# Cross-attention and gated attention on one core: the second batch's scores, the residual copies, the second norm and the last unit's denominators in another order

## The chip, the core and the metric

The kernel runs on one core of one Trainium2 chip. The metric is the device time of one execution in microseconds (us); the time of a kernel is the median of its runs. The engines are named as in the profile: PE (TensorE), with its weight loads apart as PEld, DVE (VectorE), ACT (ScalarE), POOL (GpSimd) and SP (SyncE, which here only issues DMAs).

## The reference, cut to what matters

```python
x = x + xattn(layernorm(x), ctx, ctx)      # x: 2 x 1024 x 256, ctx: 2 x 64 x 256
x = x + ffn(layernorm(x))
# xattn: q = ln Wq + bq, k = ctx Wk + bk, v = ctx Wv + bv; softmax(q k) v
# ffn, 8 heads of 64:
s = sigmoid(x Ws); keep the 3 largest of the 8 heads of each token, others 0
q = x Wq; k, v = x Wkv
out_h = softmax(q_h k_h / 8) v_h           # 1024 x 1024 scores for each head and batch
result = sum over h of (out_h Wo_h + bo_h) * score_h
```

All data is float32.

## The kernel before

The 2048 tokens are 16 tiles of 128 (`g` from 0 to 15; batch 0 has tiles 0 to 7). A unit `u` of the second attention is one head of one batch, and there are 16 (`U`), the two batches in turn. Each engine has a program written out by hand; the programs meet only at semaphores, and an instruction that waits holds all behind it on its engine.

**Cross-attention.** Wq and the keys are folded into `foldT`, so `scores1(b)` on PE makes the scores of a batch from the transposed input `xnT` alone, into one half of `psM`. DVE's `shifted_scores1(b)` scales them, adds the bias, takes the maximum and subtracts it (`sub1_done`); ACT's `exp1(b)` follows, DVE's `weights1(b)` inverts the sums, PE's `turn_prob(b)` transposes, ACT's `keep_probT(b)` copies the result out, and PE's `out1(b)` multiplies by the values, two tiles at a time. For tiles 0 to 3 DVE adds the output to the residual `x_sb` from PSUM. For tiles 4 to 15 ACT copies it, scaled, into `xn` (`keep_cross(g)`) and POOL adds it to `x_sb`. `keep_busy(n, dst)` is n transposes of the identity that nobody reads.

**Second norm.** DVE takes the statistics of each tile (`row_stats`, `variances`), ACT's `std(2)` the square root, for which ACT needs another function table (`load_table`), DVE inverts (`invert_std(2)`, `shifts(2)`). ACT norms the even tiles of batch 0, DVE the odd ones (`norm(g)`). PE's `turn_xn(k)` transposes two tiles, ACT's `keep_xT_hi(k)` keeps the rounded part, DVE's `keep_xT_lo(k)` the rest. `project(0, half)` waits for `keep_xT_lo` of `k` = 2 and 3; from there PE goes through values, gate logits, maxima and the units.

**Bias split.** POOL splits `bo` into two parts (`bo_st`), which only the last projection reads.

**Units.** For each of 8 key tiles `t` PE makes the scores (`score_tile`, six products, then `less_max`, two), ACT the exponential (`exp_tile`), and POOL sums the tiles into `acc` (`add_probs`; for the last unit DVE does, `add_last`). `pv_tile` multiplies by the values into `psO`. `denominators(u)` sums `acc` over the partitions on PE, ACT's `keep_den` copies it, SP moves it (`weigh` on SP), DVE inverts and weighs it (`weigh` on DVE), SP spreads it to `wide` through DRAM, DVE's `scale_o`, ACT's `keep_o_hi` and DVE's `keep_o_lo` make the two parts that `project_out` reads. In the last unit (u = 15) the denominators of unit 14 and the ends of units 13 and 14 are fitted between the key tiles, ACT also splits `wo` in four pieces (`split_wo_hi`, DVE's `split_wo`), and `project_out(0)` does heads 0 to 6 ahead of the last four `pv_tile` and head 7 behind them (it waits `o_done` 15, which is `keep_o_lo(14)`).

Of the kernel before, what the change touches and what calls it, by code (L numbers as in the profile page):

```python
# [5 lines left out]
P = 128  # L6
F32 = mybir.dt.float32
F32R = mybir.dt.float32r
ALU = mybir.AluOpType
ACT = mybir.ActivationFunctionType  # L10
# [6 lines left out]
def build(nc, x, x_t, ctx_t, wq1, bq1, wk1_t, bk1, wv1_t, bv1, wq2, wkv2, ws2, wo2, bo2, out):  # L17
# [5 lines left out]
    NT = T // P  # L23
    G = B * NT
    U = B * H
# [27 lines left out]
    with ExitStack() as top:  # L53
# [102 lines left out]
        def bank(n):  # L156

            return psS[:, n // 2, (n % 2) * HALF:(n % 2 + 1) * HALF]
# [15 lines left out]

        def den_bank(w):

            return bank(0) if w < U - 2 else unit_half(psO, w // (U - 1))

        def qk_bank(z, half):

# [136 lines left out]
        def unit_half(src, half):  # L317

            return src[:, half * HALF:(half + 1) * HALF]
# [149 lines left out]
        def _(pool):  # L469
# [60 lines left out]
            pool.wait_ge(wv_split, 1)  # L530
            nc.gpsimd.tensor_tensor(wv_lo[:, :, :], wv_raw[:, :, :], wv_hi[:, :, :], ALU.subtract).then_inc(wv_split, 1)

            pool.wait_ge(bo_landed, 16 * 16)
            nc.gpsimd.tensor_copy(bo_st[:, :, :], bo_raw[:, :, :]).then_inc(bo_split, 1)
            pool.wait_ge(bo_split, 1)
# [1 line left out]
                low = slice(half * DH + DH // 2, (half + 1) * DH)  # L537
                nc.gpsimd.tensor_tensor(bo_st[low, :, :], bo_raw[low, :, :], bo_st[low, :, :], ALU.subtract).then_inc(bo_split, 1)
            pool.wait_ge(bo_split, 3)
            for g in range(NT // 2, G):  # L540
                pool.wait_ge(cross_kept, g - NT // 2 + 1)
                nc.gpsimd.tensor_tensor(x_sb[:, g, :], x_sb[:, g, :], xn[:, g, :], ALU.add).then_inc(x1b_done, 1)
            for r in range(G // 4):
                store_v(r)

# [16 lines left out]
        def _(act):  # L562
# [8 lines left out]
            def load_table(function):  # L571

                n = next(tables)
                act.activation(spare[:, n:n + 1], zero[:, :], function)
# [8 lines left out]
            def std(n):  # L583

                act.wait_ge(eps_added, n + 1)
                part = rstd[:, (n % B) * NT:(n % B + 1) * NT]
                act.activation(part, part, ACT.Sqrt).then_inc(std_done, 1)

            def norm(g):

                act.wait_ge(shift_done, g // NT + 1)
                act.activation(xn[:, g, :], x_sb[:, g, :], ACT.Identity, bias=shift[:, g:g + 1],
                               scale=rstd[:, g:g + 1]).then_inc(xn2_done, 1)

            def keep_xT_hi(k):
                act.wait_ge(xn_turned, k + 1)
                act.copy(xT_hi[:, :, 2 * k * P:(2 * k + 2) * P].rearrange("p c (g q) -> p g c q", q=P),
                         turned_bank(k).rearrange("p (g c q) -> p g c q", g=2, c=CC)).then_inc(xT_hi_kept, 1)
# [5 lines left out]
            def keep_probT(b):  # L604
                act.wait_ge(prob1_turned, b + 1)
                act.copy(probT[:, b, :], bank(b)).then_inc(probT_kept, 1)
# [48 lines left out]
            spread_v1(1)  # L655
            keep_probT(0)
            exp1(1)
            load_table(ACT.Sqrt)
            for g in range(NT // 2, NT):
                keep_cross(g)  # L660
            keep_probT(1)
            std(2)
            norm(0)
            norm(2)
            keep_xT_hi(0)
            norm(4)
            keep_xT_hi(1)
            norm(6)
            keep_xT_hi(2)
            keep_xT_hi(3)  # L670
            for g in range(NT, NT + 4):
# [91 lines left out]
            for u in range(U):  # L763
                if u:
                    keep_o_raw(u - 1)
                for t in range(NT):
                    exp_tile(NT * u + t)
                    if u == U - 1 and t < 4:
                        split_wo_hi(t)
                    if t == 2 and u == U - 1:  # L770
                        keep_den(u - 1)
                    if t == 4 and u == U - 1:
                        keep_o_hi(u - 2)
                    if t == 5 and u == U - 1:
                        keep_o_hi(u - 1)
                if u + 2 < U:
                    for half in range(NH):
                        keep_hi(u + 2, half)
                if u + 1 < U:
                    keep_max(u + 1)  # L780
                if 0 < u < U - 1:
                    keep_den(u - 1)
                if 1 < u < U - 1:
                    keep_o_hi(u - 2)
# [6 lines left out]
        def _(dve):  # L791
# [26 lines left out]
            def norm(g):  # L818
                dve.tensor_scalar(xn[:, g, :], x_sb[:, g, :], mean_var[:, g, 0:1], rstd[:, g:g + 1],
                                  ALU.subtract, ALU.mult).then_inc(xn2b_done, 1)  # L820
# [71 lines left out]
            weights1(1)  # L892
            invert_std(2)
            shifts(2)
            norm(1)
            norm(3)
            keep_xT_lo(0)
            norm(5)
            keep_xT_lo(1)
            norm(7)  # L900
            keep_xT_lo(2)
            keep_xT_lo(3)

# [150 lines left out]
            for t in range(NT):  # L1054
                if t:
                    add_last(t)
                if t < 4:
                    split_wo(t)
                if t == 3:
                    scale_o(U - 3)  # L1060
                    weigh(U - 2)
                if t == 4:
                    keep_o_lo(U - 3)
                if t == 5:
                    scale_o(U - 2)
                if t == 6:
                    keep_o_lo(U - 2)

            def finish_pair(k):
# [20 lines left out]
        def _(pe):  # L1090
# [81 lines left out]
            for cc in range(CC):  # L1172
                pe.matmul(psO[:, HALF:HALF + C], ctxT[:, cc, :], wvT[:, cc, :], start=(cc == 0), stop=False)
            pe.matmul(psO[:, HALF:HALF + C], ones_row[:, :], bv_sb[:, :], start=False, stop=True).then_inc(v1_done, 1)
            keep_busy(15, bank(3)[:, 0:P])
            pe.wait_ge(xT_in[1], 16)
            scores1(1, range(NT // 2))
            turn_prob(0)
            scores1(1, range(NT // 2, NT))
            pe.wait_ge(v1_spread, 2 * B)  # L1180
            out1(0)
            turn_prob(1)
            out1(1)
            pe.wait_ge(sub1_done, 1)
            keep_busy(12, psM[:, 0:P])
            for k in range(4):
                turn_xn(k)

# [170 lines left out]
            def pv_tile(u, t):  # L1359

                if t == 0:
                    pe.wait_ge(v_fetched[u % NS], 16 * (u // NS + 1))

                    if u < U - 1:
                        pe.wait_ge(max_found, found(u + 1, NT - 1))
                    else:
                        pe.wait_ge(den_kept, u)
                pe.wait_ge(exp_done, NT * u + t + 1)
                for half in range(NH):
                    mm = pe.matmul(unit_half(psO, 0)[rows(half), :], v_raw[u % NS][:, t, :],  # L1370
                                   unit_half(prob[:, (NT * u + t) % NPB, :], half), start=(t == 0), stop=(t == NT - 1))
                mm.then_inc(pv_done, 1)

            def denominators(u):

                if u < U - 1:
                    pe.wait_ge(sum_done, (NT - 1) * (u + 1))
                else:
                    pe.wait_ge(last_summed, NT - 1)
                if u < U - 2:  # L1380

                    pe.wait_ge(exp_done, NT * (u + 2) - 1)
                elif u < U - 1:

                    pe.wait_ge(o_raw_kept, u + 1)
                for part in range(ND):
                    mm = pe.matmul(den_bank(u)[part * DW:(part + 1) * DW, 0:T // ND], ones[:, :],  # L1387
                                   acc[:, u % 2, part * T // ND:(part + 1) * T // ND], start=True, stop=True)
                mm.then_inc(den_done, 1)
# [19 lines left out]
            for u in range(U):  # L1409
                for t in range(NT):  # L1410
                    if u + 1 < U:
                        max_pair(u + 1, t)
                    score_tile(u, t)
                    less_max(u, t)
                    if u == U - 1 and t == 1:
                        denominators(u - 1)
                    if u == U - 1 and t == 4:
                        for k in range(4):
                            pv_tile(u, k)
                if u + 2 < U:  # L1420
                    if (u + 2) % B == 0:
                        pe.wait_ge(wqk_split, 2 * ((u + 2) // B + 1))
                    for half in range(NH):
                        pe.wait_ge(max_found, found(u + 1, NT - 2 + half))
                        project(u + 2, half)
                if u + 1 < U:
                    turn_max(u + 1)
                    if u:
                        denominators(u - 1)
                else:  # L1430

                    pe.wait_ge(wo_split, 4)
                    pe.wait_ge(max_kept, U)
                    pe.wait_ge(o_done, U - 3)
                    project_out(0, range(H - 1))
                for k in range(0 if u + 1 < U else 4, NT if u + 1 < U else NT - 2):
                    pv_tile(u, k)
# [47 lines left out]
```

## Time and profile before

| | |
|---|---|
| median of 3 runs | 431.88 us (430.67 to 431.91) |
| profiled execution, device time | 433.66 us |
| its span, first to last instruction | 431.9 us |
| mean granted TensorE clock | 0.988 of full |
| PE busy | 416.8 us (97%) |
| POOL busy | 298.8 us (69%) |
| DVE busy | 292.2 us (68%) |
| ACT busy | 214.6 us (50%) |

The rows below are of the profiled execution; their times count from the start of its span. A row of a timeline gives the start, the time from the first start to the last end, the engine, the line, the operation and how many there were; in brackets stands how long the engine had been idle and what released it. Matmuls overlap, so the pitch between starts tells their cost.

### The profile page before, as it was taken

The numbers are of one execution on the slowest core, as the hardware profiler recorded it, in microseconds if no ns is written. First come the engines' busy times: TensorE is split into PE (matmuls) and PEld (weight loads), VectorE is DVE, ScalarE is ACT, GpSimd is POOL, SyncE is SP. The second block draws the span as 40 slices with busy tenths as digits, with TensorE's granted clock in tenths as the row PEclk, the third lists the DMA queues.
The fourth block names the chain that finished last, engine by engine and source line by source line (L and its number), as shares of the span: only waits on it lengthen the run. The fifth ranks groups of instructions, "written<-read, shape, count | busy, mean of one in ns | idle before, by whom it ended". The sixth has DMA issues, their size and how long they took to land.

```text
span 431.9 us, 7518 instructions
## 1 busy us (share of the span) xinstructions
PE 416.8 (97%) x2888; PEld 265.1 (61%) x2888; DVE 292.2 (68%) x416; ACT 214.6 (50%) x303; POOL 298.8 (69%) x163
## 2 busy tenths in 40 slices
PE   8977999999999999999999999999999999989996
PEld 7866766774655556464747465655656474635696
DVE  4875586783657769695959595776869595947532
ACT  1345573473636556373727373645546382835300
POOL 2190601387989799979997997999799979780000
PEclk9998999999999999999999999999999999998999
DMA  8800333683131213212221323131221212500532
GB/s 277 278 19 2 98 97 109 184 290 77 26 92 28 76 34 86 50 50 50 68 51 49 76 56 88 27 87 32 73 47 54 51 50 50 124 26 22 202 123 99
DMA packets 30373, 36.48 MB, mean 84 GB/s; under 512 B 13441, under 2 KB 19970, under 8 KB 29954
## 3 DMA queue, kind: packets, MB, share of 16 engines
q1 hardware_dynamic: 27936, 31.09, 25.5%
q0 software_dynamic: 1152, 4.19, 3.2%
q10 hardware_dynamic: 1250, 0.72, 0.6%
q8 instruction: 23, 0.38, 0.3%
q14 instruction: 12, 0.10, 0.1%
HBM read 18.95 MB, written 8.52 MB: 64 GB/s over the span
## 4 chain that ended last, share of the span: by engine, by line
PE 86%; POOL 4%; ACT 3%; DMA 3%; DVE 2%; issue 1%; POOLq 1%; SPq 0%; DVEq 0%; ACTq 0%
PE psO L1370 24%; PE psS L1344 19%; PE psS L1355 7%; PE psM L1194 6%; PE psO L1194 5%; PE psM L1227 4%; POOL acc L510 3%; PE psO L1227 3%; PE psS L1404 3%; PE psS L1255 3%; PE psM L1404 2%; PE psS L1145 2%; PE psS L1387 2%; DMA bv_sb<-in_L_xattn_bv_dram 2%; PE psS L1138 1%; DMA max_rows<-max_turn 1%
## 5 line engine op out<-in xcount | busy, mean ns | idle before, releaser
L510 POOL TENSOR_TENSOR acc<-acc,prob 128x1024 f32<-128x1024 f32 x90 | 222.1, 2468 | 13.2 <-POOL acc L510 0.5
L730 ACT ACTIVATE prob<-psS 128x1024 f32<-128x1024 f32 x128 | 131.4, 1028 | 30.0 <-PE psS L1355 16.3
L1370 PE MATMUL psO<-prob,v_raw 128*64 128x512 f32 x512 | 113.6, 595 | 0.0
L925 DVE TENSOR_REDUCE row_max<-psM 128x2 f32<-128x1024 f32 x60 | 73.6, 1226 | 23.0 <-PE psM L1227 23.0
L1370 PEld LDWEIGHTS psO<-prob,v_raw 128*64 128x64 f32 x512 | 35.3, 137 | 70.2 <-issue 69.2
L925 DVE TENSOR_REDUCE row_max<-psO 128x2 f32<-128x1024 f32 x60 | 73.6, 1227 | 0.6 <-PE psO L1227 0.6
L752 ACT COPY o_raw<-psO 128x512 f32<-128x512 f32 x16 | 9.4, 588 | 94.5 <-PE psO L1370 94.5
L1355 PE MATMUL psS<-max_rows,minus 64*128 64x512 f32 x256 | 51.2, 393 | 0.4 <-DMA max_rows<-max_turn 0.4
L1344 PE MATMUL psS<-qk_hi 64*128 64x512 f32 x128 | 51.1, 399 | 0.2 <-ACT prob L730 0.2
L1344 PE MATMUL psS<-qk_hi,k_hi 64*128 64x512 f32 x128 | 51.1, 399 | 0.0
L1344 PE MATMUL psS<-qk_hi,k_lo 64*128 64x512 f32 x128 | 50.5, 394 | 0.0
L1344 PE MATMUL psS<-qk_hi,qk_lo 64*128 64x512 f32 x128 | 50.5, 394 | 0.0
L1344 PE MATMUL psS<-qk_lo,qk_hi 64*128 64x512 f32 x128 | 50.4, 394 | 0.0
L1344 PE MATMUL psS<-qk_lo,k_hi 64*128 64x512 f32 x128 | 50.4, 394 | 0.0
L510 POOL TENSOR_TENSOR acc<-prob 128x1024 f32<-128x1024 f32 x15 | 36.0, 2402 | 18.3 <-ACT prob L730 17.8
L1008 DVE RECIPROCAL rden<-den 64x16 f32<-64x16 f32 x16 | 3.9, 244 | 50.3 <-DMA den<-den_sb 50.3
L1344 PEld LDWEIGHTS psS<-qk_hi 64*128 64x128 f32 x128 | 23.6, 184 | 11.5 <-ACT prob L730 10.3
L1227 PE MATMUL psM<-qk_hi 64*128 64x512 f32 x68 | 29.0, 427 | 0.0
L1227 PE MATMUL psM<-k_hi,qk_hi 64*128 64x512 f32 x68 | 29.0, 426 | 0.0
L1355 PEld LDWEIGHTS psS<-max_rows,minus 64*128 64x128 f32 x256 | 24.7, 187 | 6.1 <-issue 0.8
L1344 PEld LDWEIGHTS psS<-qk_hi,k_hi 64*128 64x128 f32 x128 | 23.6, 184 | 6.6 <-ACT prob L730 4.5
L1020 DVE TENSOR_TENSOR o_raw<-o_raw,wide 128x512 f32<-128x512 f32 x16 | 25.4, 1590 | 1.9 <-DMA wide<-weight_d 1.9
(192 smaller groups left out, 780.0 us busy)
## 6 DMA issues: line engine op xcount, KB each, us to landing
k_hi<-qk_hi SPq DMA_DIRECT2D x32, 128.0 KB, 2.2
k_lo<-qk_lo SPq DMA_DIRECT2D x32, 128.0 KB, 2.3
v_d<-xnT POOLq DMA_DIRECT2D x8, 512.0 KB, 4.0
v_raw<-v_d SPq DMA_DIRECT2D x16, 256.0 KB, 3.2
wide<-weight_d SPq DMA_DIRECT2D x32, 128.0 KB, 2.9
x_sb<-in_x_dram SPq DMA_DIRECT2D x4, 512.0 KB, 8.0
xnT<-in_x_t_dram SPq DMA_DIRECT2D x2, 1024.0 KB, 10.9
base_d<-x_sb SPq DMA_DIRECT2D x1, 2048.0 KB, 8.9
```

Source lines behind the costliest of these rows:

```text
L510: nc.gpsimd.tensor_tensor(acc[:, u % 2, :], *ins, ALU.add).then_inc(sum_done, 1)
L730: act.activation(prob[:, s % NPB, :], psS[:, s % 2, :], ACT.Exp, scale=SCALE).then_inc(exp_done, 1)
L752: act.copy(o_raw[:, w % 2, :], unit_half(psO, 0)).then_inc(o_raw_kept, 1)
L925: dve.reduce_max(row_max[:, :, tile, half], max_bank(p)[:, :].rearrange("p (g k) -> p g k", g=NH), AX.X).then_inc(max_found, 1)
L1020: dve.tensor_tensor(o_raw[:, w % 2, :], o_raw[:, w % 2, :], wide[:, :], ALU.mult).then_inc(o_scaled, 1)
L1194: mm = pe.matmul(qk_bank(z, half), w[:, cc, half * DH:half * DH + P], xT[:, cc, b * T + half * HALF:b * T + (half + 1) * HALF], start=(n = ...
L1227: mm = pe.matmul(unit_half(psM if v == 0 else max_bank(p), g), qk_hi[s][rows(g), g, t * P:(t + 1) * P], keys_of(qk_hi, k_hi, s, g, half), ...
L1255: mm = pe.matmul(bank(g % 4), xT[:, cc, g * P:(g + 1) * P], w[:, cc, :], start=(n == 0 and cc == 0), stop=(n == 2 and cc == CC - 1))
L1344: pe.matmul(unit_half(psS[:, n % 2, :], g), keys_of(*keys, s, g, half)[:, view], queries[s][rows(g), g, :], start=(term == 0), stop=False)
L1355: mm = pe.matmul(unit_half(psS[:, n % 2, :], g), minus[rows(g), :], max_rows[u % 2][rows(g), :], start=False, stop=True)
L1370: mm = pe.matmul(unit_half(psO, 0)[rows(half), :], v_raw[u % NS][:, t, :], unit_half(prob[:, (NT * u + t) % NPB, :], half), start=(t == 0) ...
L1404: mm = pe.matmul(final_bank(FINAL_AT[k], half), o[rows(half), b, h, t * P:(t + 1) * P], w[rows(half), h, :], start=False, stop=(h == H - 1 ...
```

## The change

On PE, `scores1(1)` for all 8 tiles follows the value product at once, without the 15 `keep_busy` ahead of it and without `turn_prob(0)` between its halves; `keep_busy` of 10 and of 5 stand ahead of and behind `out1(1)` in place of 12 behind it. ACT does `keep_cross(4..7)` and `keep_probT(1)` ahead of the table load, and all four norms ahead of the first `keep_xT_hi`; DVE does its four norms ahead of the first `keep_xT_lo`. POOL adds tiles 4 to 7 ahead of the bias split. In the last unit PE makes unit 14's denominators after key tile 4 in place of 1, into `psM` in place of `psO`, and the copies, weights and scalings of units 13 and 14 move later on ACT and DVE.

```diff
-            return bank(0) if w < U - 2 else unit_half(psO, w // (U - 1))
+            return bank(0) if w < U - 2 else unit_half(psM, 0) if w < U - 1 else unit_half(psO, 1)
...
 # POOL
+            def add_cross(g):
+                pool.wait_ge(cross_kept, g - NT // 2 + 1)
+                nc.gpsimd.tensor_tensor(x_sb[:, g, :], x_sb[:, g, :], xn[:, g, :], ALU.add).then_inc(x1b_done, 1)
+
+            for g in range(NT // 2, NT):
+                add_cross(g)
             pool.wait_ge(bo_landed, 16 * 16)
             nc.gpsimd.tensor_copy(bo_st[:, :, :], bo_raw[:, :, :]).then_inc(bo_split, 1)
...
-            for g in range(NT // 2, G):
-                pool.wait_ge(cross_kept, g - NT // 2 + 1)
-                nc.gpsimd.tensor_tensor(x_sb[:, g, :], x_sb[:, g, :], xn[:, g, :], ALU.add).then_inc(x1b_done, 1)
+            for g in range(NT, G):
+                add_cross(g)
...
 # ACT
             exp1(1)
-            load_table(ACT.Sqrt)
             for g in range(NT // 2, NT):
                 keep_cross(g)
             keep_probT(1)
+            load_table(ACT.Sqrt)
             std(2)
             norm(0)
             norm(2)
+            norm(4)
             keep_xT_hi(0)
-            norm(4)
+            norm(6)
             keep_xT_hi(1)
-            norm(6)
             keep_xT_hi(2)
...
-                    if t == 2 and u == U - 1:
+                    if t == 4 and u == U - 1:
                         keep_den(u - 1)
-                    if t == 4 and u == U - 1:
                         keep_o_hi(u - 2)
-                    if t == 5 and u == U - 1:
+                    if t == 7 and u == U - 1:
                         keep_o_hi(u - 1)
...
 # DVE
-            norm(1)
-            norm(3)
+            for g in range(1, NT, 2):
+                norm(g)
             keep_xT_lo(0)
-            norm(5)
             keep_xT_lo(1)
-            norm(7)
             keep_xT_lo(2)
...
                 if t == 3:
                     scale_o(U - 3)
-                    weigh(U - 2)
                 if t == 4:
                     keep_o_lo(U - 3)
-                if t == 5:
+                    weigh(U - 2)
+                if t == 7:
                     scale_o(U - 2)
-                if t == 6:
                     keep_o_lo(U - 2)
...
 # PE
-            keep_busy(15, bank(3)[:, 0:P])
             pe.wait_ge(xT_in[1], 16)
-            scores1(1, range(NT // 2))
+            scores1(1, range(NT))
             turn_prob(0)
-            scores1(1, range(NT // 2, NT))
             pe.wait_ge(v1_spread, 2 * B)
             out1(0)
             turn_prob(1)
+            pe.wait_ge(sub1_done, 1)
+            keep_busy(10, psM[:, 0:P])
             out1(1)
-            pe.wait_ge(sub1_done, 1)
-            keep_busy(12, psM[:, 0:P])
+            keep_busy(5, psM[:, 0:P])
...
-                        pe.wait_ge(den_kept, u)
+                        pe.wait_ge(o_raw_kept, u)
...
-                    pe.wait_ge(o_raw_kept, u + 1)
+                    pe.wait_ge(max_kept, U)
...
-                    if u == U - 1 and t == 1:
+                    if u == U - 1 and t == 4:
                         denominators(u - 1)
-                    if u == U - 1 and t == 4:
                         for k in range(4):
                             pv_tile(u, k)
...
                     pe.wait_ge(wo_split, 4)
-                    pe.wait_ge(max_kept, U)
+                    pe.wait_ge(den_kept, U - 1)
```

## Rows read from the trace of the kernel before

**Rows 1.** Timeline of PE, 0 to 62 us.

```profile
11.66 3.75 PE L1123 MATMUL psM<-foldT,xnT 128*128 128x64 f32 x32 [0.18 <-ACT fold_b L640]
16.20 1.13 PE L1173 MATMUL psO<-wvT,ctxT 128*128 128x256 f32 x4 [0.79 <-DMA bv_sb<-in_L_xattn_bv_dram]
17.89 1.86 PE L1145 MATMUL psS<-ident 128*128 128x128 f32 x15
23.49 1.95 PE L1138 MATMUL psS<-v,probT 128*128 128x256 f32 x8
...
30.74 3.61 PE L1138 MATMUL psS<-v,probT 128*128 128x256 f32 x8 [2.79 <-ACT probT L606]
37.30 1.04 PE L1106 MATMUL psS<-ident,xn 128*128 128x128 f32 x8
...
41.79 1.19 PE L1194 MATMUL psM<-xT_hi,wqk_hi 128*128 128x512 f32 x2 [0.47 <-DVE xT_lo L847]
```

**Rows 2.** Stretches: busy us by engine, granted clock (1.00 is full), DMA.

```profile
2.00:7.40 5.40, 5.40 (x28) 5.40 (x28) 1.76 (x3) 1.49 (x2) 1.82 (x6) 1.00 1.02 307
31.00:34.00 3.00, 3.00 (x8) 2.34 (x8) 2.42 (x13) 0.21 (x1) 1.17 (x2) 0.50 0.00 0
41.50:44.00 2.50, 2.21 (x5) 1.83 (x6) 1.42 (x4) 1.91 (x5) 1.61 (x3) 0.50 0.03 7
```

**Rows 3.** Timeline of PE, 365 to 432 us.

```profile
387.83 0.64 PE L1387 MATMUL psO<-acc,ones 128*32 128x256 f32 x8 [1.80 <-POOL acc L510]
...
406.16 0.39 PE L1404 MATMUL psM<-wo_hi,o_hi 64*128 64x256 f32 x2
```

**Rows 4.** The tile `xnT`: its DMAs, and their times from issue to landing.

```profile
L392 SPq DMA_DIRECT2D xnT<-in_x_t_dram x2: 507/1580/2652, 2.3 to 4.0; - x2
...
DMA to landing us min/median/max: 8.5/10.9/13.2
```

**Rows 5.** Timeline of DVE, 10 to 75 us.

```profile
21.85 0.20 DVE L842 RECIPROCAL rsum<-sum 128x8 f32<-128x8 f32 x1
23.69 0.70 DVE L827 TENSOR_TENSOR psM<-psM,rstd 128x512 f32<-128x512 f32 x1 [1.64 <-PE psM L1123]
...
32.20 0.43 DVE L794 BATCH_NORM_STATS2 stats<-x_sb 128x6 f32<-128x256 f32 x1 [0.26 <-POOL x_sb L542]
```

**Rows 6.** Timeline of ACT, 10 to 75 us.

```profile
26.61 0.63 ACT L602 ACTIVATE prob<-prob 128x512 f32<-128x512 f32 x1 [4.07 <-DVE prob L834]
27.26 1.28 ACT L574 ACT_TABLE_LOAD   x1
...
28.66 1.55 ACT L611 ACTIVATE xn<-psO,rsum 128x256 f32<-128x256 f32 x4
...
34.51 1.09 ACT L592 ACTIVATE xn<-x_sb,shift,rstd 128x256 f32<-128x256 f32 x2 [0.88 <-DVE shift L815]
```

**Rows 7.** Timeline of POOL, 10 to 75 us.

```profile
26.02 0.60 POOL L534 CAST bo_st<-bo_raw 128x512 fp32r<-128x512 f32 x1
...
29.40 2.77 POOL L542 TENSOR_TENSOR x_sb<-x_sb,xn 128x256 f32<-128x256 f32 x4
```

**Rows 8.** Chain of waits: start, length, engine, tile and line.

```profile
366.45 0.69 PE psS L1344 x6
...
389.69 1.28 PE psS L1344 x6
```

**Rows 9.** Timeline of ACT, 375 to 432 us.

```profile
386.08 0.61 ACT L736 CAST wo_hi<-wo_raw 128x512 fp32r<-128x512 f32 x1
386.59 1.03 ACT L730 ACTIVATE prob<-psS 128x1024 f32<-128x1024 f32 x1
387.50 0.62 ACT L736 CAST wo_hi<-wo_raw 128x512 fp32r<-128x512 f32 x1
```

**Rows 10.** Timeline of DVE, 375 to 432 us.

```profile
395.14 0.17 DVE L1014 TENSOR_TENSOR weight<-rden,gate 64x16 f32<-64x16 f32 x1
...
400.61 0.69 DVE L1020 TENSOR_TENSOR o_raw<-o_raw,wide 128x512 f32<-128x512 f32 x1 [0.57 <-DMA wide<-weight_d]
```

## The prediction

> **What bounds the kernel now.** I read the page first (PE is busy 97% of the span), then the chain of waits, then the timelines of each engine over the two stretches that the diff touches, and at last the granted clock there. From the first projection at 41.79 us to the end, the chain is PE nearly throughout, so whatever PE saves before 41.79, or loses and regains in the last unit, reaches the end. The changed stretches hold the two places where PE stands or crawls.
>
> Early: PE begins the second batch's `out1` at 30.74 after standing 2.79 us for ACT's `keep_probT(1)` [rows 1]. ACT had that copy behind the table load and four `keep_cross` [rows 6]. When PE resumes, its granted clock is 0.50, the 1.2 GHz level, and the first eight `out1` matmuls take 3.61 us where the same eight took 1.95 at full clock [rows 1, 2]. So the transposes of the normed tiles start only at 37.30, though ACT's first norm began at 34.51 [rows 1, 6]. After further short stands the clock is 0.50 again as the first projection starts [rows 2].
>
> Late: in unit 15 PE stands 1.80 us before unit 14's denominators, because POOL is still summing that unit [rows 3]. After it the clock falls for a while: six score matmuls take 1.28 us against 0.69 [rows 8].
>
> **Early part, step by step.** The 15 fillers from 17.89 go, so `scores1(1)` can start there if its input has landed: the second half of `xnT` was issued at 4.0 and took 13.2, so it is there at 17.2 [rows 1, 4]. The eight tiles take 3.75 as the first batch did, to 21.7 [rows 1]. DVE is free after the reciprocal at 22.05 and starts `shifted_scores1(1)` there and not at 23.69: 1.6 us earlier [rows 5]. If the input came only as late as the old start of the scores, most of these 1.6 us would be lost; that is the lower bound of this term, and I take the landing row. `turn_prob(0)` now follows at 21.7, and `out1(0)` can start near 23.0 rather than 23.49 [rows 1], which DVE does not feel, since its first residual add comes at 24.9.
>
> `exp1(1)`, 26.61 before, is over at 25.6. `out1(0)` takes about 3.7 us, to 26.7; ACT's four `keep_cross` (pitch 0.39) follow its last two pairs and end at 27.5, and `keep_probT(1)`, a copy of about 0.6, at 28.1 instead of 30.7 [rows 1, 6]. PE meanwhile does `turn_prob(1)` (to 27.3) and ten fillers (1.2 us at the pitch of the fifteen), so it goes into `out1(1)` at 28.5 without a long stand, at full clock: 3.7 us, to 32.2, and 0.6 for five fillers [rows 1]. PE is ready for the first `turn_xn` at 32.8, against 37.30.
>
> The norms must be ready as well. POOL is free at 26.0 now that the bias split (26.02 to the first add at 29.40: 3.4 us) stands behind; its four adds, 0.69 each, follow the copies from 26.2 to 29.0 [rows 7]. DVE's four residual adds and statistics of tiles 0 to 3 end near 28.3, so its last statistics start at 29.3 instead of 32.20: 2.9 us [rows 5]. The table load comes at 28.1, takes 1.28 (1.4 with its first use), and is over at 29.6, hidden under DVE's statistics; `std(2)` wants it at 30.5, a cover of 0.9 [rows 6]. The norm starts at 34.51 − 2.9 = 31.6; four on ACT at 0.53 each end at 33.7 [rows 6]. Then `keep_xT_hi` at 0.49 each: the third ends at 35.2, its `keep_xT_lo` (0.7, behind two others) at 36.15, and PE starts the projection at about 36.3 instead of 41.79: **5.5 us** [rows 1, 5]. PE needs its four `turn_xn` (0.5 each from 32.8) by then and has them at 34.9. In the order of the change the first `keep_xT_hi` waits for all four ACT norms; in the old order the last norms would wait for PE, so I cost this at nothing.
>
> The Trainium skill, "ScalarE: Activation LUTs", section "What ACT_TABLE_LOAD costs", adds a drain of about 1380 ns to a load of 1283 ns. By this the load after `keep_probT(1)` would end only at 30.8, `std(2)` would wait 0.5 us, and the early gain would be 5.0. The trace agrees on the load and not on the drain: 1.28 us, straight behind `exp1(1)`, with a copy running at 28.66 [rows 6].
>
> The bias split now lies between POOL's adds of tiles 7 and 8, 29.0 to 32.4. The add of tile 8 needs ACT's copy of tile 8, behind the last `keep_xT_hi` at 35.7, so the cover is 3.7 us; nobody reads `bo_st` before the last unit. Past that cover each us would delay the second norm.
>
> What PE then does in the projection is the open size. The clock is 0.50 there for about as long as it was in `out1(1)`, whose eight matmuls lost 3.61 − 1.95 = 1.7 us by it; the projection loses an estimated 1.5 [rows 1, 2]. PE stands about 1.4 us before them in the new order. In this trace a stand of 2.79 and one of 1.80 were followed by the lower clock [rows 1, 2, 3, 8], one of 0.79 at 16.20 was not [rows 1]. So this lies between; I take the low clock again, no change, and keep 1.5 us more of gain for the range.
>
> **Last unit, step by step.** The denominators go from after key tile 1 to after key tile 4. POOL is done at 387.8 and PE would reach them at about 390.05, so the stand of **1.80 us** goes [rows 3]. The two tiles at low clock cost 4/3 × 1.28 = 1.71 each against 0.92, so **1.58** goes if the clock stays up [rows 8]. A new wait takes part of it: ACT now paces tiles 2 to 4, since each exponential (pitch 0.91) is followed by a quarter of `wo` (pitch 0.51): 1.42 per tile against PE's 0.92. PE stands about 0.3, 0.5 and 0.5, together **1.3** [rows 9]. Everything behind it on PE waits with it. Net: 1.80 + 1.58 − 1.3 = **2.1 us**.
>
> `keep_den(14)` moves behind the fifth exponential, to about 391.8; `project_out(0)` now waits for it, but PE is there only at 397.4, so the new bank costs nothing with 5 us of cover. DVE's `weigh(14)` comes behind `keep_o_lo(13)`, done at 396.3 and not 395.31. From there the weights took 5.3 us through DRAM to `wide` (400.6) [rows 10]; now 401.6. `scale_o(14)` (0.69), `keep_o_hi` (0.6) and `keep_o_lo` (0.7) end at 403.5 [rows 10]. PE wants them before head 7, at 406.16 − 2.1 = 404.1 [rows 3]: 0.6 us to spare. Past it, each us late is a us lost, with unit 15's denominators and all further projections queued behind. SP copies the residual back behind that spread, 1 us later than before, which only DVE's first final add feels.
>
> **Sum.** 5.5 + 2.1 = 7.6 us. On the profiled execution's own 433.66 us that gives 426.1; the median of the runs shown, 431.88, is 1.8 below it, and the same difference off the median gives **424.3 us**. What a measurement of this kernel can tell from no change is about 0.3%, 1.3 us.
>
> **Rivals.**
> *The projection runs at full clock.* The 1.4 us stand is followed by no drop: 1.5 us more, 422.8. For it: PE is busy without a long stand from 28.5. Against it: most of the last 2.7 us before the stand are transposes.
>
> *The ACT-paced tiles lower the clock.* PE's three stands of 0.3 to 0.5 us within 4 us may do what the one of 1.80 did. Then 1.5 us of the late gain goes again: 425.8.
>
> *The fillers do not hold the clock up.* Then `out1(1)` runs at 0.50 as before, 1.9 us longer, `turn_xn` starts at 34.7, the projection at about 37.6: 425.6. Against it: 28 fillers ran from 1.76 to 7.6 us at a granted 1.00 [rows 2]. The Trainium skill, "TensorE: Matmul & The Clock Gate", section "Part 4: PE-mode transpose", says that transposes do not count as PE-busy; by that rule this rival holds. The trace does not settle it, for the clock stood at 1.00 from the start.
>
> *The early chain moves little.* The input lands late or DVE's statistics stay the bound; the gain is then near 4 us in all: 427.9.
>
> *Slower: the last scaled unit arrives late.* `scale_o(14)` and its two successors hold `project_out(0)` from 404.1 on. To undo the whole gain, and 1.3 us more, `wide` would have to land 9.5 us after the 401.6 above; the row shows 5.3 us for the whole way [rows 10]. It would read 433.2.
>
> *Nothing.* PE's gain is given back at the first unit, where SP's `set_max(0)` and the store of the residual run: about 431.5.
>
> **How the numbers follow.** Forecast 0.42 (its own range 423.4 to 425.2), full clock in the projection 0.24, ACT-paced low clock 0.12, fillers 0.08, little early 0.08, nothing 0.03, slower 0.03. The range goes from 0.8 below the full-clock case, 422.0, to 427.0, which takes in the low-clock rivals and leaves out the upper part of the small-gain case, nothing and slower. Faster by over 0.3%: 0.94; within: 0.03; slower: 0.03.
>
> **What would show it.** After: `scores1(1)` on PE at 17.9 in one run of 32; DVE's second `shifted_scores1` at 22.1; `out1(1)` at 28.5 with granted clock 1.00; the first projection at 36.3; no stand of PE on POOL's sums in unit 15, but waits on ACT's exponentials; head 7 of `project_out(0)` some 7.6 us earlier in the span. I am wrong if the projection starts later than 37.5, if PE stands on `o_lo` before head 7, or if the clock is low in stretches that were at full level.

## The result

The changed kernel takes 0.984 of the time of the kernel before (95% interval 0.981 to 0.987): 425.4 to 427.2 us in the executions that the ratio compares, where 424.3 was forecast. Its other 7 executions of 13 had a mean granted clock of 0.973 to 0.988, took 432.0 to 436.5 us and are left out of the ratio; over all 13 the median is 431.96 us, against 432.70 for 13 of the kernel before.

The timeline of PE in a second trace of the changed kernel (span 423.9 us, mean granted clock 0.999), which answers to [rows 1]:

```profile
17.84 3.79 PE L1125 MATMUL psM<-foldT,xnT 128*128 128x64 f32 x32
...
27.99 1.99 PE L1140 MATMUL psS<-v,probT 128*128 128x256 f32 x8
...
36.89 0.70 PE L1195 MATMUL psM<-xT_hi,wqk_hi 128*128 128x512 f32 x2 [1.23 <-DVE xT_lo L852]
```

The stand of 2.79 us before the second `out1` is gone, `out1(1)` runs at full clock (1.99 us against 3.61), and the projection starts at 36.89 instead of 41.79: 4.9 us. The projection's twelve matmuls are at full clock too: the first value product follows at 39.77, where it was 45.95, and the lead is then 6.2 us. It is still 6.1 us at unit 14's `pv_tile` (370.80 against 376.90), so none of it is given back on the way.

DVE in the same trace, answering to [rows 5]:

```profile
21.97 0.67 DVE L832 TENSOR_TENSOR psM<-psM,rstd 128x512 f32<-128x512 f32 x1
...
30.13 0.89 DVE L808 TENSOR_SCALAR rstd<-mean_var 128x8 f32<-128x8 f32 x1
...
31.95 0.42 DVE L820 SCALAR_TENSOR_TENSOR shift<-mean_var,rstd 128x8 f32<-128x8 f32 x1
```

ACT, answering to [rows 6]:

```profile
27.35 0.59 ACT L612 COPY probT<-psS 128x512 f32<-128x512 f32 x1
27.96 1.28 ACT L580 ACT_TABLE_LOAD   x1
...
31.05 0.21 ACT L593 ACTIVATE rstd<-rstd 128x8 f32<-128x8 f32 x1 [1.60 <-DVE rstd L808]
32.40 1.58 ACT L598 ACTIVATE xn<-x_sb,shift,rstd 128x256 f32<-128x256 f32 x3 [1.14 <-DVE shift L820]
```

POOL, answering to [rows 7]:

```profile
29.73 2.61 POOL L545 TENSOR_TENSOR bo_st<-bo_raw,bo_st 32x512 fp32r<-32x512 f32 x2
```

One thing to see here: the epsilon add on DVE (`rstd<-mean_var`) takes 0.89 us and the shift 0.42, where each took 0.17 before. Both end as POOL's two halves of the bias split end (29.73 + 1.3 = 31.0, and 32.34). The trace of the kernel before has the epsilon add at 0.17 us, and it already held a hint: DVE's weighing of unit 13, while POOL summed, took 1.74 us, where that of unit 14, without POOL beside it, took 0.17 [rows 10]. DVE before:

```profile
33.21 0.17 DVE L803 TENSOR_SCALAR rstd<-mean_var 128x8 f32<-128x8 f32 x1
...
380.69 1.74 DVE L1014 TENSOR_TENSOR weight<-rden,gate 64x16 f32<-64x16 f32 x1
```

PE in the last unit, the same trace of the changed kernel, answering to [rows 3]:

```profile
370.80 7.09 PE L1371 MATMUL psO<-prob,v_raw 128*64 128x512 f32 x32
...
380.13 0.50 PE L1345 MATMUL psS<-qk_hi,k_hi 64*128 64x512 f32 x1 [0.20 <-ACT prob L736]
...
381.56 0.50 PE L1345 MATMUL psS<-qk_hi,k_hi 64*128 64x512 f32 x1 [0.22 <-ACT prob L736]
...
383.00 0.50 PE L1345 MATMUL psS<-qk_hi 64*128 64x512 f32 x1 [0.23 <-ACT prob L736]
...
384.14 0.64 PE L1388 MATMUL psM<-acc,ones 128*32 128x256 f32 x8
384.71 3.65 PE L1371 MATMUL psO<-prob,v_raw 128*64 128x512 f32 x16
...
398.17 0.39 PE L1405 MATMUL psM<-wo_hi,o_hi 64*128 64x256 f32 x2 [0.15 <-DVE o_lo L1029]
398.72 0.64 PE L1388 MATMUL psO<-acc,ones 128*32 128x256 f32 x8
```

and in the kernel before:

```profile
376.90 7.09 PE L1370 MATMUL psO<-prob,v_raw 128*64 128x512 f32 x32
...
388.40 0.49 PE L1344 MATMUL psS<-qk_hi,k_hi 64*128 64x512 f32 x1
...
392.93 3.65 PE L1370 MATMUL psO<-prob,v_raw 128*64 128x512 f32 x16
...
406.71 0.64 PE L1387 MATMUL psO<-acc,ones 128*32 128x256 f32 x8
```

PE no longer waits for POOL, but three times for ACT ahead of key tiles 2 to 4, and at head 7 for DVE. From the start of unit 14's `pv_tile` to unit 15's denominators it needs 370.80 to 398.72, 27.9 us; before it was 376.90 to 406.71, 29.8. So 6.1 us come from the early part and 1.9 from the last unit, 8.0 in all: 431.9 − 423.9. In the last unit 2.12 us are won up to unit 15's own first `pv_tile` (16.03 to 13.91 us from unit 14's), and 0.23 are given back behind it (13.78 to 14.01).

### The profile page after: what moved, and what is told of

It is laid out like the page before. It is cut to its first block, busy times and chain, and to the rows that moved or that the text cites. A ratio compares the mean times of both kernels' runs of the same rounds, so it can differ in the third digit from the quotient of the medians.

```text
span 432.4 us, 7494 instructions
## 1 busy us (share of the span) xinstructions
PE 419.8 (97%) x2876; PEld 266.5 (62%) x2876; DVE 292.7 (68%) x416; ACT 214.5 (50%) x303; POOL 298.9 (69%) x163
## 4 chain that ended last, share of the span: by engine, by line
PE 83%; DVE 7%; DMA 4%; ACT 3%; issue 1%; POOL 1%; SPq 1%; DVEq 0%; ACTq 0%; POOLq 0%
PE psO L1371 24%; PE psS L1345 18%; PE psS L1356 6%; PE psM L1195 6%; PE psO L1195 5%; PE psM L1228 4%; PE psO L1228 3%; PE psS L1405 3%; PE psS L1256 3%; DVE row_max L928 2%; DMA bv_sb<-in_L_xattn_bv_dram 2%; PE psS L1388 2%; PE psM L1125 2%; PE psM L1405 1%; PE psS L1147 1%
```

## The experiments

**The two halves, and the changed kernel again.** `early_only` has all of the change up to the second norm and the last unit as before; `late_only` the reverse; `after_again` is the changed kernel itself.

```diff
 # late_only: everything in front of the units as before; early_only: the reverse
+            return bank(0) if w < U - 2 else unit_half(psM, 0) if w < U - 1 else unit_half(psO, 1)
...
-                    if u == U - 1 and t == 1:
+                    if u == U - 1 and t == 4:
                         denominators(u - 1)
```

Expected of `after_again`: 

> The changed kernel once more, for its trace where the clock stays up. If the forecast's steps hold, the first projection starts near 36 us in the span and the span is about 424 us. If the early steps failed for another reason than the clock, the projection starts later than 37.5 us though the granted clock is 1.00 from 16 to 36 us.

Expected of `early_only`: 

> The early half of the change alone, the last unit as before. By the forecast's steps: 5.5 to 7 us less than before (about 425 to 426.5 us). By the rival in which the early chain moves little: 1 to 2 us less. The span from the first projection to the end is then that of before.

Expected of `late_only`: 

> The last unit's part of the change alone. By the forecast's steps: 2.1 us less than before (about 429.8 us), no stand of PE on POOL's sums in unit 15 and no low clock there. By the rival in which ACT's pace lowers the clock: 0.6 us less.

Measured: `after_again` 0.983 (0.978 to 0.988), the trace above. `early_only` 0.985 (0.979 to 0.991); in its trace the first projection starts at 36.62, so the early steps stand alone. `late_only` 0.998 (0.994 to 1.002): by the time alone it can't be told from nothing, and the 2.1 us expected do not show. By its trace the last unit needs 28.2 us from unit 14's `pv_tile` to unit 15's denominators (378.40 to 406.58), 1.6 less than before, and the three waits on ACT stand where they were forecast; but this `pv_tile` starts 1.5 us later than before (376.90), behind an early part that is the same program.

The old last unit behind an early part without low clock shows what the clock cost it, and what else holds it. PE in `early_only`:

```profile
370.51 7.09 PE L1372 MATMUL psO<-prob,v_raw 128*64 128x512 f32 x32
...
381.49 0.64 PE L1389 MATMUL psO<-acc,ones 128*32 128x256 f32 x8 [1.86 <-POOL acc L510]
382.06 0.50 PE L1346 MATMUL psS<-qk_hi,k_hi 64*128 64x512 f32 x1
...
384.38 0.49 PE L1346 MATMUL psS<-qk_hi 64*128 64x512 f32 x1 [0.20 <-ACT prob L735]
...
385.50 3.65 PE L1372 MATMUL psO<-prob,v_raw 128*64 128x512 f32 x16
...
397.54 2.00 PE L1372 MATMUL psO<-prob,v_raw 128*64 128x512 f32 x8 [0.43 <-ACT prob L735]
400.63 0.64 PE L1389 MATMUL psO<-acc,ones 128*32 128x256 f32 x8 [0.54 <-DVE acc L1042]
```

A stretch of the same trace (380 to 400 us; the granted clock is the third figure from the end), and DVE's weighing of unit 14 with the scaling that waits for it:

```profile
380.00:400.00 20.00, 17.68 (x138) 9.55 (x138) 14.03 (x17) 10.40 (x15) 1.43 (x1) 1.00 0.38 126
```

```profile
388.71 0.17 DVE L1017 TENSOR_TENSOR weight<-rden,gate 64x16 f32<-64x16 f32 x1
...
395.22 0.69 DVE L1023 TENSOR_TENSOR o_raw<-o_raw,wide 128x512 f32<-128x512 f32 x1 [2.59 <-DMA wide<-weight_d]
```

Here the clock is 1.00 throughout after a stand of 1.86. Key tiles 2 to 4 take 3.44 us (382.06 to 385.50), against 4.53 before with the low clock (388.40 to 392.93): the old order does win 1.1 us at full clock. Yet from unit 14's `pv_tile` to unit 15's denominators it takes 30.1 us (370.51 to 400.63), not less than the 29.8 of the kernel before, for behind key tile 4 it takes 15.1 us against 13.8. There PE stands 0.43 us for ACT's exponential and 0.54 for DVE's last sum. In the old order ACT's last two exponentials stand behind `keep_o_hi(14)`, which needs `wide`, and `wide` came 6.3 us after the weighing (388.88 to 395.22), where it was 5.3 in the trace before [rows 10]; in the other kept traces it is 5.8 to 6.5. In the new order `keep_o_hi(14)` stands behind the last exponential, and only head 7 has to wait for it. How much of these 1.3 us the old order loses in every execution, this one trace does not show.

**Fillers where they used to be.** The first trace of the changed kernel (span 432.4 us) holds the other kind of execution. PE and stretches:

```profile
17.14 1.83 PE L1175 MATMUL psO<-wvT,ctxT 128*128 128x256 f32 x4 [0.84 <-DMA bv_sb<-in_L_xattn_bv_dram]
...
20.05 7.09 PE L1125 MATMUL psM<-foldT,xnT 128*128 128x64 f32 x32
```

```profile
18.00:34.00 16.00, 15.23 (x53) 12.49 (x52) 8.80 (x18) 3.89 (x9) 6.46 (x6) 0.50 0.14 39
```

After the first batch's 64-column scores and a stand of 0.84 us the clock is at 0.50, the 1.2 GHz level, from 17.4 to 34.5 us. The second batch's scores take 7.09 instead of 3.79, and the projection starts at 45.45.

```diff
+            keep_busy(15, bank(3)[:, 0:P])
             pe.wait_ge(xT_in[1], 16)
             scores1(1, range(NT))
```

Expected of `fill15`: 

> The changed kernel with the 15 fillers put back ahead of the second batch's scores. The profiled execution of the changed kernel had a granted clock of 0.50 from 17.3 to 34.5 us, where the fillers used to be. If the fillers are what keeps the clock up there, every execution has a mean clock of at least 0.99 and lies within 2 us of 426 (PE's scores then end at 23.5 and hold up DVE by 1.4 us). If they have no part in it, about half of the executions have a mean clock of 0.98 and lie at 432 to 436, as without them.

Measured: neither. 4 of 12 executions have a mean clock of 1.00 (426.5 to 428.7 us), 8 have 0.988 to 0.992 (430.8 to 436.7). Ratio 0.990 (0.986 to 0.995). The timeline and stretches of `fill15`:

```profile
17.43 1.50 PE L1175 MATMUL psO<-wvT,ctxT 128*128 128x256 f32 x4 [1.21 <-DMA bv_sb<-in_L_xattn_bv_dram]
...
20.02 3.46 PE L1147 MATMUL psS<-ident 128*128 128x128 f32 x15
23.27 4.45 PE L1125 MATMUL psM<-foldT,xnT 128*128 128x64 f32 x32
```

```profile
19.00:24.00 5.00, 5.00 (x21) 4.35 (x22) 2.07 (x4) 2.10 (x5) 4.50 (x6) 0.50 0.26 62
25.00:35.00 10.00, 9.23 (x63) 8.30 (x63) 7.00 (x15) 4.31 (x8) 2.80 (x5) 1.00 0.00 1
```

The clock has fallen before these fillers begin, behind the same scores and a stand of 1.21 us. With them it is back before 25 us, about 7 us after it fell; without them it stayed low for 17. So the 15 fillers do not prevent the fall, they shorten it. The other executions fit this: the 8 low ones here have mean clocks of 0.988 to 0.992, while 14 of the 16 low ones without any of these fillers (counted below) have 0.984 or less. Whether the fall at 17 us also comes in the kernel before is not known: the two traces with its early part, `before` and `late_only`, do not have it.

**Fillers in the stand, and the bias split later.** Fillers where PE stands anyway, ahead of the value product, and after the first transposes; and POOL's split behind its last adds.

```diff
 # fillgap; fillmix has both of these
+            keep_busy(8, bank(3)[:, 0:P])
             pe.wait_ge(v1_landed, 32)
...
             turn_prob(0)
+            keep_busy(6, bank(3)[:, 0:P])
 # bias_later; fillmix_bias is fillmix with it
+            for g in range(NT, G):
+                add_cross(g)
             pool.wait_ge(bo_landed, 16 * 16)
...
-            for g in range(NT, G):
-                add_cross(g)
```

Expected of `fillgap`: 

> The changed kernel with 8 fillers while PE waits for the value weights, between the two rounds of 64-column scores. If the stand there is what lets the clock fall, at most 1 execution in 6 has a mean clock of 0.985 or less, and the time of the others is unchanged (the stand is 0.8 to 1.2 us long, the fillers 1.0). If the thin scores themselves do it, 2 in 5 or more have it still.

Expected of `fillmix`: 

> The changed kernel with one filler behind each tile of the first batch's scores, the 8 fillers in the stand and 6 behind the first transposes of the probabilities, 21 in all, none in front of work that DVE or ACT waits for at full clock. If thin work and stands together let the clock fall, no execution has a mean clock of 0.985 or less, and all lie within 2 us of 425.7. If fillers do not count, 2 in 5 or more have it.

Expected of `bias_later`: 

> The changed kernel with POOL's bias split behind the adds of tiles 8 to 15 instead of between those of tiles 7 and 8. In the trace of the changed kernel DVE's two small operations behind the variances take 0.89 and 0.42 us while POOL splits the bias, against 0.17 each before. If the split holds DVE up, both are back at 0.17, the first norm comes about 0.8 us earlier and the time falls by 0.7 to 0.8 us (about 0.2%) at the same granted clock. If the longer operations have another cause, they stay, and the time with them.

Expected of `fillmix_bias`: 

> Both of these together, as the version to beat the changed kernel: about 425 us, 0.7 us less than the changed kernel where that keeps its clock, and no execution above 428. If fillers do not count, the spread of the changed kernel (425 to 435) comes back.

`fillmix` as it ran holds the 8 and the 6 only, 14 in all: the one behind each tile stood outside the loop and came to nothing. Measured: `fillgap` 0.985 (0.980 to 0.990), one execution of 6 at a mean clock of 0.988 (431.7 us), the others 426.0 to 427.2 us. That one is its trace, and the stand has only moved: PE waits for the second half of `xnT`, behind the value product.

```profile
18.86 5.73 PE L1125 MATMUL psM<-foldT,xnT 128*128 128x64 f32 x32 [1.04 <-DMA xnT<-in_x_t_dram]
```

`fillmix` 0.986 (0.981 to 0.992), two of 6 at 0.987 and 0.992, so the "no execution" held only for 0.985, and these two (432.0 and 428.9 us) lie outside the 2 us as well. `bias_later` 0.983 (0.976 to 0.991) with 4 of 6 executions at 0.988 or less, as without fillers; its two at full clock took 424.6 and 424.9. `fillmix_bias` 0.981 (0.977 to 0.985): all 6 at full clock, 424.7 to 426.3.

What the bias split costs shows without the clock in it, between `fillmix` and `fillmix_bias`, both at 1.00. DVE in `fillmix`:

```profile
30.82 0.63 DVE L806 BATCH_NORM_AGGREGATE mean_var<-stats 128x2 f32<-128x6 f32 x8
31.48 0.88 DVE L808 TENSOR_SCALAR rstd<-mean_var 128x8 f32<-128x8 f32 x1
...
33.29 0.41 DVE L820 SCALAR_TENSOR_TENSOR shift<-mean_var,rstd 128x8 f32<-128x8 f32 x1
33.62 1.37 DVE L824 TENSOR_SCALAR xn<-x_sb,mean_var,rstd 128x256 f32<-128x256 f32 x4
```

and in `fillmix_bias`:

```profile
30.50 0.62 DVE L806 BATCH_NORM_AGGREGATE mean_var<-stats 128x2 f32<-128x6 f32 x8
31.16 0.17 DVE L808 TENSOR_SCALAR rstd<-mean_var 128x8 f32<-128x8 f32 x1
...
32.26 0.17 DVE L820 SCALAR_TENSOR_TENSOR shift<-mean_var,rstd 128x8 f32<-128x8 f32 x1
32.34 1.38 DVE L824 TENSOR_SCALAR xn<-x_sb,mean_var,rstd 128x256 f32<-128x256 f32 x4
```

From the variances to the first norm it is 2.80 us against 1.84: the split between the adds costs 0.96 us, (0.88 − 0.17) + (0.41 − 0.17) = 0.95 of it in the two operations. The means of the executions at full clock (0.998 and more) differ by 426.9 − 425.6 = 1.3.

**The weighing first, and fillers between the tiles.**

```diff
 # weigh_first, on fillmix_bias
                 if t == 4:
+                    weigh(U - 2)
                     keep_o_lo(U - 3)
-                    weigh(U - 2)
 # fill_tiles, on fillmix_bias: in scores1(0), behind each tile but the last
+                    if t < NT - 1:
+                        keep_busy(between, bank(3)[:, 0:P])
 # all_three: both
```

Expected of `weigh_first`: 

> The kernel of 14 fillers and the later bias split, and in the last unit DVE's weighing of unit 14 ahead of the low part of unit 13. In the changed kernel PE stands 0.15 us (0.51 in another trace) for DVE's low part of unit 14 before head 7. If the chain behind the weighing sets that, the weights are ready 0.6 us earlier, the stand is gone, and the time falls by 0.2 to 0.5 us. If ACT's exponentials set the pace there, nothing changes.

Expected of `fill_tiles`: 

> The kernel of 14 fillers and the later bias split, now with one filler between each two tiles of the first batch's scores (7 more, 0.8 us in work that DVE does not want before 17.5 us). If denser work there is what holds the clock, every execution has a mean clock of 0.99 or more and the time is the same (about 425.6). If they come too late for what waits, the time grows by up to 0.8 us.

Expected of `all_three`: 

> All of these together: about 425.2 us in every execution, that is 0.5 us less than the changed kernel where that keeps its clock, with no execution above 428.

Measured: `weigh_first` 0.979 (0.975 to 0.984), 424.6 to 425.9 us. PE's stand before head 7, in `fillmix_bias`:

```profile
394.52 3.65 PE L1375 MATMUL psO<-prob,v_raw 128*64 128x512 f32 x16
398.71 0.38 PE L1409 MATMUL psM<-wo_hi,o_hi 64*128 64x256 f32 x2 [0.54 <-DVE o_lo L1029]
399.26 0.64 PE L1392 MATMUL psO<-acc,ones 128*32 128x256 f32 x8
```

and in `weigh_first`, where head 7 follows without one:

```profile
393.44 3.65 PE L1375 MATMUL psO<-prob,v_raw 128*64 128x512 f32 x16
397.62 0.64 PE L1392 MATMUL psO<-acc,ones 128*32 128x256 f32 x8
```

From `pv_tile` to the denominators it is 4.18 us against 4.74: 0.56 less. The medians, 425.25 and 425.67, come from two chips and ranges that overlap, so the gain is shown by the traces and not by the times. `fill_tiles` 0.982 (0.977 to 0.987), 425.7 to 427.6, mean clock 0.995 or more; `all_three` 0.981 (0.976 to 0.986), 425.1 to 426.6, with a median of 425.9 and not the 425.2 expected. The 7 fillers between the tiles buy nothing that the 14 did not already have, and cost 0.7 by the medians on one chip (`all_three` 425.92, `weigh_first` 425.25). They do not keep every fall away either: the trace of `fill_tiles` has a short one ahead of the scores, at 0.50 from 12.0 to 14.5 us, behind a stand of 2.27 us.

Over all kernels with the change's early part and without fillers in the stand or ahead of the second scores, 16 of 31 executions had a mean clock below 0.995, all of them 0.988 or less; with the stand filled it was 1 of 6, with 14 or 21 fillers 2 of 30 (the two of `fillmix`). The last three kernels, 18 of the 30, had no kernel without fillers on their chip; on the chip of the four before, it was 4 of 6 without, 1 of 6 with 8 and 2 of 12 with 14. `weigh_first` has the lowest ratio: it beats the kernel before by 2.1%, and all its executions lie where only the better half of the changed kernel's do; its interval does not set it apart from `fillmix_bias`.

## Why the prediction was right or wrong

The early schedule was right almost to the row. `scores1(1)` at 17.9 (17.84), DVE at 22.05 (21.97), `out1(0)` near 23.0 (22.83), `keep_probT(1)` over at 28.1 (27.94), `out1(1)` at 28.5 (27.99) and at full clock, `turn_xn` at 32.8 (33.05).

**Step that failed, early:** "the bias split now lies between POOL's adds of tiles 7 and 8 ... the cover is 3.7 us", costed at nothing. POOL's cover was there, but the split runs while DVE does the small operations ahead of the second norm, and holds two of them up: `std(2)` came at 31.05 and not 30.5, the norm at 32.40 and not 31.6, the projection at 36.89 and not 36.3. That is 0.96 us by `fillmix` against `fillmix_bias`; without it the projection would have come before the forecast, as in `weigh_first`, which starts `scores1(1)` at 17.86 and the projection at 35.98. The Trainium skill, "GPSIMD Engine Reference", section "8. Key points", says that POOL shares its SBUF interfaces with VectorE, and names as what contends VectorE's instructions "in a 2-port perf mode or with two SBUF inputs". The trace agrees for two operations, 0.17 against 0.89 and 0.42, of which the shift has two inputs; which mode the epsilon add ran in, no run shows. The cost of an off-path step was looked for on its own engine only.

**The clock in the projection:** I took the low level again; it was the rival with full clock that came, behind a stand of 1.23 us. So the early part gave 4.9 instead of 5.5 up to the projection, and 1.3 more in it, 6.2 in all.

**Terms mis-sized, late:** the net 2.1 came, as 2.12 us from unit 14's `pv_tile` to unit 15's first (13.88 to 13.92 us in all eleven traces of the new order, 16.03 before), but two of its terms were too large and cancel. "The two tiles at low clock cost 4/3 × 1.28 = 1.71 each against 0.92, so 1.58 goes if the clock stays up": in `early_only` the old order at full clock takes 14.99 for this stretch (370.51 to 385.50), or 13.13 without its stand of 1.86, where before it was 16.03 − 1.80 = 14.23. So the clock was worth 1.10, as the old order too waits for ACT there (0.20 before key tile 4). The new wait on ACT, "together 1.3", is 13.91 − 13.13 = 0.78 on the same measure: 1.80 + 1.10 − 0.78 = 2.12. Its pace came as forecast: key tiles 2, 3 and 4 start 1.43 apart (380.13, 381.56, 383.00) where 1.42 was worked out. That both errors were near 0.5 is luck. The rival in which these waits lower the clock did not come: from 380 to 400 us it is 1.00 in the changed kernel's trace.

**The spare before head 7:** "0.6 us to spare" was none. The weights were ready 12.4 us after the start of key tile 0, as forecast (377.8 to 390.2), but `wide` came 5.8 us later and not 5.3, and PE stood 0.15 us, in the traces of `fillmix_bias` and `fill_tiles` 0.54 and 0.62, in `fillmix` 0.87. So PE does stand on `o_lo` before head 7, which the prediction had named as a sign of being wrong. `weigh_first` takes this away.

**The sum:** the profiled executions differ by 8.0 us where 7.6 was forecast, and that is near in part by luck: 0.6 less up to the projection, 1.3 more in it, 0.2 given back behind key tile 4. The last step, 1.8 us off for the distance of the median from the profiled execution, did not hold: the changed kernel's executions at full clock have a median of 425.6, not 424.3. Beside the experiments the kernel before took 433.3 to 436.0 us in the executions with a mean clock of 0.988, that of the profiled one, and 431.5 to 432.4 in 13 of 16 with 0.992 or more. So the 1.8 was, as far as these show, time at low clock, which the sum had already counted as gained.

**What I did not price:** the 15 fillers removed. I saw that PE would run on without them, and asked of the ten new ones whether they hold the clock; the reverse, that taking some away leaves a fall unmended, was not among the rivals. Half the executions fell, and lost about 9 us; by `fill15`, with falls of about 5 us (medians 431.8 and 426.7), the missing fillers are some 4 of these. The prediction's other sign for being wrong, low clock "in stretches that were at full level", came in these.

The fillers rival itself fell: `out1(1)` ran at full clock behind ten of them. I had said that the trace does not settle it, and misread its rows. PE before:

```profile
1.76 5.84 PE L1145 MATMUL psS<-ident 128*128 128x128 f32 x28 [1.76 <-POOL ones L477]
7.44 1.06 PE L1152 MATMUL psO<-ctxT,wkT 128*128 128x128 f32 x8
8.33 0.71 PE L1145 MATMUL psS<-ident 128*128 128x128 f32 x5
```

The 28 fillers go at 0.20 us each (1.76 to 7.44), near the 0.22 of the 15 at a granted 0.50 in `fill15`; the eight matmuls of the same size behind them go at 0.11, as 15 fillers do at 1.00 [rows 1]. So they did not run at the 1.00 that the stretch shows [rows 2], and the clock rose while PE did nothing but fillers. The Trainium skill, "TensorE: Matmul & The Clock Gate", section "Part 4: PE-mode transpose", says that the full clock does not engage for transposes, as they do not count as PE-busy in the same way. These rows differ, and so do `fill15`, where the clock rose behind 15 of them, and the 14 or 21 that took the low executions from 16 in 31 to 2 in 30; for this kernel the measurement decides. The drain that the Trainium skill, "ScalarE: Activation LUTs", section "What ACT_TABLE_LOAD costs", adds to a table load did not show either: load at 27.96, its first use at 29.25.

What stays open: why a given execution falls and the next doesn't. In the four traces with this fall it follows the 64-column scores and a stand behind them, and the stands vary with when DMAs land: PE waited 0.84 and 1.21 us for the value bias in two, 1.04 and 1.91 us for `xnT` in `fillgap` and `bias_later`, for neither in `after_again` and `early_only`, which kept their clock. So the landing of `xnT` at 17.2, from one trace, does not hold in every execution either: in three traces PE waited for it until about 18.9. But `fillmix` stood 0.88 us for the value bias and kept its clock, behind 8 fillers. And `fillgap` and `fillmix_bias`, which are the same program on PE up to there, stood alike for `xnT`, 1.04 and 1.02 us, both until 18.86, and only the first fell, at about 20.4, ahead of where the second has its other 6 fillers (22.92). So the landing and the stand do not decide alone; what else does was not tried.

## What to carry to other kernels

Moving work of POOL out of the way of its own queue can put it beside DVE's small operations on the critical chain; look at what DVE does in that very stretch, not only at POOL's next waiter. Before fillers are taken out, look for what comes ahead of them: a fall of the clock that they mend is not seen in a trace in which it did not happen, so compare the clocks of several executions. And a stretch at low clock gives back less than its price where another engine sets the pace in it: run the old order at full clock before you count that term, and compare it stretch by stretch, since a wait further on can hide what the clock gave. Where an engine's clock is in question, work out the pitch of its instructions and hold it against the clock column.

## What the runs showed of the hardware that was not expected

A DVE operation on 128x8 elements that takes 0.17 us took 0.73 to 0.89 beside POOL's subtraction on 32x512, in each trace with the split there, and ended with it, while the reduce of 128x512 right behind (0.67 to 0.68) was as long as before. The clock rose while PE did nothing but transposes (a pitch of 0.20 us, then 0.11). And 8 to 14 idle transposes, 1.0 to 1.9 us of work, most of it where PE stood anyway, go with 3 low executions in 36 in place of 16 in 31; a low one took some 9 us longer.
